# Swapping a maximum with a list, and five small edits, in a four-layer graph kernel

## The chip, the cores and the metric

The kernel runs on 1 core of one Trainium2 chip. The metric is the device time of one execution in microseconds. The kernel before takes 2178.84 us (median of 3 runs, 2177.77 to 2185.17).

## The reference

Eight graphs of 1024 nodes with 128 features and a 0/1 adjacency matrix go through four layers, each `x = x + layer(relu(layernorm(x)), adj)`. Layer 0 takes, for each node, the maximum over the features of its first 25 neighbours (fewer where it has fewer) and multiplies it, beside the node's own features, with a weight matrix. Layers 1 to 3 are graph attention; layer 2 has four heads and a bias, the others one head.

```python
# layer 0
scores = where(adj != 0, -arange(N), -inf); vals, idx = top_k(scores, 25)
feats  = where(vals > -inf, X[idx], -inf);  agg = feats.max(axis=2)
agg    = where(degree <= 25, maximum(agg, 0), agg)
out    = relu(concatenate([X, agg]) @ W + b)
# layers 1 to 3 (per head)
h  = x @ W (+ b in layer 2);  s1 = h @ a1;  s2 = h @ a2
e  = leaky_relu(s1[:, None] + s2[None, :], 0.2)
p  = softmax(where(adj > 0, e, -9e15), axis=-1);  out = p @ h   (elu in layer 1)
```

## The kernel before, in words

All engines are programmed by hand in one block: each has its own list of work and waits on counting semaphores. A batch is one graph, cut into 8 tiles of 128 nodes. The loop `turn(b, ...)` goes over the 8 batches. What it does for batch b (the rest of layer 0, then layers 1, 2 and 3) is interleaved with layer 0 of batch b + 1: mask transposes, ranks, lists, gathers and maxima. The places of these are written in tables at the top of `graph_layers`: a key `(layer, i)` is the step i of a layer, -1 is the place ahead of its attention. Each engine's `beside` runs what stands at its place.

Layer 0 in pieces: `make_codes` (TensorE) and `list_sets` (VectorE, table `LISTS`) make a tile's list of 24 rows to fetch; `gather` (GpSimd, L462 to L471) issues 22 indirect DMAs a tile (15 in batch 0), one for each listed row, into one of three slots; `take_maximum` (VectorE, table `MAXIMA`, L574 to L591) reduces the 22 rows of a slot in two halving steps (L586) and a reduce (L590), whose semaphore frees the slot. GpSimd waits in order: for the tile's list (`index_ready`), then for a free slot (`gather_free`), so the gathers of tile 4 wait for the maximum of tile 1. The last maximum of a batch, tile 7, stands in `turn` (L869), ahead of layer 1 of that batch. The remaining 3 neighbours of each half are found by one-hot matrices: `pick` (L622, VectorE), `unit` (L1303, TensorE) and `fold` (L632, L635, VectorE).

An attention layer: norm (VectorE), transposes and features `wh` (L1393, TensorE, with ScalarE's copies L1099), in layer 2 a bias sum (L724, VectorE), then the largest score: L727, transpose L1429, L731, L733, second small product L1431, L736 to L743. `spread_s1` (L1403, TensorE) writes a head's scores to all partitions in two halves of 512 columns, ahead of the transpose. ScalarE makes exponentials (L1125, L1126, L1133, L1134), splits the weighted features into three bf16 parts with VectorE (L1131, L766, L1138, L773) and makes rough edges from the scores (`rough_edges`, L1092). VectorE makes edges of them with the mask: `split_edges` in layers 1 and 3 (L701, L704), `mark_edges` in layer 2 as a minimum (L713) or, for tiles 4 to 7 of head 0, straight from the scores in PSUM (L715). The constant `ALONE` sets how many tiles of head 0 go through ScalarE. TensorE then sums over edges: layers 1 and 3 have 8 steps of 48 matmuls (L1479), layer 2 has two groups of 8 steps, two heads each, of 72 (L1487, L1492). Step i needs all 8 edge tiles j; its result goes to bank i % 2, is scaled by ScalarE (L1158) and added up for pairs of steps by VectorE (L815 to L835). The heads 2 and 3 of layer 2 get their rough edges between ScalarE's scalings of steps 0 to 6 (`second_group`). `ranks`, `near` and masks of the next batch pass through TensorE and ScalarE between the steps (L1276, L1065, L1264, L1048, L1040).

## Time and profile before

| | |
|---|---|
| median of 3 runs | 2178.84 us |
| the profiled execution | 2178.25 us, of which the span 2176.2 us |
| busy: TensorE, VectorE, ScalarE, GpSimd | 1633.7, 1610.1, 1056.7, 1492.4 us |
| granted TensorE clock, mean | 0.839 of 2.4 GHz |
| gathers | 1352 indirect DMAs of 1102 ns each on GpSimd |

The span runs from the first instruction's start to the last one's end. Busy times are of one execution and are shares of stages with different limits, so they don't say by themselves what bounds the kernel. In a row of the trace the first number is the start in us from the span's start, the second the duration; the text in brackets is the idle time of that engine just before, and who ended it. "issue" there means that the engine waited for nothing that the profile shows.

### The profile page before, as it was taken

Reading aid. Unit: us, or ns where it says so; the run is one execution under the profiler, and the core shown is the slowest. Engines: PE = TensorE matmul, PEld = TensorE weight load, DVE = VectorE, ACT = ScalarE, POOL = GpSimd, SP = SyncE. Lnnn points to the kernel's source line nnn. Section 1 sums busy time; section 2 is a strip of 40 time slices with the busy share of each in tenths; the row PEclk is TensorE's granted clock in tenths of the full one; section 3 lists DMA queues with packets and bytes.
Section 4 is the critical chain, followed back from the end, with each engine's and each line's share of the span. In section 5 each row is a group of like instructions: output and inputs, shape, how many; then the busy total and the mean of one; then the engine's idle time right before and its main releaser. Section 6 shows DMA issues by size and latency. Waiting matters only on the chain.

```text
span 2176.2 us, 49853 instructions
## 1 busy us (share of the span) xinstructions
PE 1633.7 (75%) x20347; PEld 1242.4 (57%) x20389; DVE 1610.1 (74%) x3984; ACT 1056.7 (49%) x2129; POOL 1492.4 (69%) x1366
## 2 busy tenths in 40 slices
PE   3979678877788586887788586886788767874586
PEld 2435547556567466576476465675475655663475
DVE  4897787868877777867877778777878688775554
ACT  3233555535645456535555447534555356433563
POOL 4787776777777777777687777777767777770000
PEclk7989789977989598987899688996889779895797
DMA  6355321333223332333212331233212321220000
GB/s 213 104 188 195 89 69 45 76 92 87 56 55 86 81 78 52 67 99 87 54 45 78 88 87 52 60 88 88 70 48 76 91 77 46 55 57 9 1 3 11
DMA packets 93175, 163.52 MB, mean 75 GB/s; under 512 B 25618, under 2 KB 59028, under 8 KB 90900
## 3 DMA queue, kind: packets, MB, share of 16 engines
q0 software_dynamic: 43264, 88.69, 17.6%
q1 hardware_dynamic: 49684, 71.65, 10.0%
q8 instruction: 161, 2.64, 0.5%
q14 instruction: 66, 0.54, 0.1%
HBM read 139.27 MB, written 20.97 MB: 74 GB/s over the span
## 4 chain that ended last, share of the span: by engine, by line
PE 31%; DVE 28%; POOL 18%; issue 10%; ACT 9%; DMA 2%; SPq 1%; DVEq 0%; POOLq 0%; ACTq 0%
POOL gathered L468 18%; PE ps_acc L1479 8%; ACT edges L1092 3%; PE ps_acc L1303 3%; PE ps_s L1276 3%; PE ps_x L1403 3%; DVE edges L701 3%; DVE edges L704 3%; PE ps_acc L1393 3%; PE ps_acc L1487 3%; DVE part L773 2%; PE ps_s L1303 2%; DVE edges L713 2%; DVE gathered L586 2%; DVE edges L715 2%
## 5 line engine op out<-in xcount | busy, mean ns | idle before, releaser
L468 POOL DMA_INDIRECT gathered<-h_table,index x1352 | 1489.9, 1102 | 471.7 <-issue 409.3
L1479 PE MATMUL ps_acc<-part,edges 128*128 128x129 bf16 x6144 | 420.3, 230 | 138.3 <-DVE edges L704 137.8
L1479 PEld LDWEIGHTS ps_acc<-part,edges 128*128 128x128 bf16 x6144 | 387.7, 102 | 162.2 <-issue 101.1
L1487 PE MATMUL ps_acc<-part,edges 128*128 128x66 bf16 x6144 | 308.1, 198 | 91.4 <-DVE edges L713 84.7
L1158 ACT ACTIVATE cols<-ps_acc,t_neg 128x33 f32<-128x33 f32 (+1 forms) x384 | 126.9, 337 | 498.1 <-PE ps_acc L1479 325.4
L1487 PEld LDWEIGHTS ps_acc<-part,edges 128*128 128x128 bf16 x6144 | 272.1, 101 | 109.3 <-DVE aggT L635 65.4
L1492 PE MATMUL ps_acc<-npart,mask 128*128 128x66 bf16 x3072 | 273.6, 201 | 0.0
L1092 ACT ACTIVATE edges<-ps_x,s_steep 128x1024 bf16<-128x1024 f32 x224 | 235.8, 1119 | 74.6 <-PE ps_x L1403 67.6
L1303 PE MATMUL ps_s<-edges,h_part 128*128 128x512 bf16 x651 | 162.4, 411 | 18.0 <-DVE aggT L632 14.8
L586 DVE TENSOR_TENSOR gathered<-gathered 128x1408 f32<-128x1408 f32 (+3 forms) x128 | 150.9, 1179 | 30.6 <-DMA gathered<-h_table,index 28.4
L713 DVE TENSOR_TENSOR edges<-edges,mask 128x1024 bf16<-128x1024 bf16 x224 | 144.5, 690 | 36.6 <-ACT edges L1092 30.0
L1492 PEld LDWEIGHTS ps_acc<-npart,mask 128*128 128x128 bf16 x3072 | 170.3, 101 | 0.0
L1031 ACT ACTIVATE h<-xc,shift,rstd 128x128 f32<-128x128 f32 x192 | 78.9, 483 | 154.4 <-DVE shift L509 154.4
L815 DVE TENSOR_TENSOR cols<-cols 128x258 f32<-128x258 f32 (+1 forms) x128 | 45.8, 358 | 126.2 <-ACT cols L1158 126.1
L1092 ACT ACTIVATE edges<-ps_s,s_steep 128x1024 bf16<-128x1024 f32 x128 | 137.7, 1207 | 0.0
L1303 PEld LDWEIGHTS ps_s<-edges,h_part 128*128 128x128 bf16 x672 | 68.0, 104 | 105.0 <-issue 24.6
L1158 ACT ACTIVATE cols<-ps_acc,t_pos 128x33 f32<-128x33 f32 (+1 forms) x384 | 126.4, 336 | 0.0
L1316 PE MATMUL ps_x<-ident,h 128*128 128x128 f32 x256 | 72.9, 336 | 65.5 <-ACT h L1031 61.5
L1393 PE MATMUL ps_acc<-wr,hT 128*128 128x131 f32 (+1 forms) x384 | 93.6, 389 | 30.0 <-ACT hT L1082 26.9
L1048 ACT ACTIVATE near<-ps_mask 128x1024 bf16<-128x1024 bf16 x64 | 65.9, 1029 | 99.6 <-PE ps_mask L1264 99.6
L1276 PE MATMUL ps_s<-near,minus_one 128*128 128x256 bf16 x700 | 111.5, 293 | 1.9 <-ACT ranks L1065 1.9
L1099 ACT ACTIVATE wh<-ps_acc 128x131 f32<-128x131 f32 (+1 forms) x192 | 51.9, 282 | 125.2 <-PE ps_acc L1393 125.0
(160 smaller groups left out, 2784.2 us busy)
## 6 DMA issues: line engine op xcount, KB each, us to landing
adj_in<-in_adj_dram SPq DMA_DIRECT2D x64, 512.0 KB
gathered<-h_table,index POOLq DMA_INDIRECT x1352
h_table<-edges SPq DMA_DIRECT2D x16, 1024.0 KB, 6.4
edges<-in_x_dram SPq DMA_DIRECT2D x8, 512.0 KB, 5.1
x_next<-h_table SPq DMA_DIRECT2D x32, 128.0 KB
h<-h_table SPq DMA_DIRECT2D x32, 128.0 KB
x_next<-in_x_dram SPq DMA_DIRECT2D x8, 512.0 KB
out_dram<-xc SPq DMA_DIRECT2D x16, 256.0 KB, 2.6
```

The costliest lines, as they stand in the source:

```text
L468: nc.gpsimd.indirect_dma_start(out=gathered[:, t % SLOTS, k * C:(k + 1) * C], out_offset=None, in_=rows, in_offset=bass.IndirectOffsetOnAx ...
L586: step(nc.vector.tensor_tensor(rows[:, 0:pairs, :], rows[:, 0:pairs, :], rows[:, left - pairs:left, :], ALU.max))
L713: ins = nc.vector.tensor_tensor(edges[:, g, t, :], edges[:, g, t, :], mask[:, t, :], ALU.min)
L1031: nc.scalar.activation(dst[:, t, :], src[:, t, :], ACT.Relu, bias=shift[:, k, t:t + 1], scale=rstd[:, k, t:t + 1]).then_inc(h_ready, 1)
L1092: nc.scalar.activation(edges[:, g, t, :], s1_row(k).rearrange("p a n -> p (a n)"), ACT.Relu, bias=s2_steep[:, at:at + 1], scale=STEEP).the ...
L1158: ins = nc.scalar.activation(halves[:, i % 4, s, g * D1:(g + 1) * D1], acc[:, g, s, :], ACT.Copy, scale=e[:, at:at + 1])
L1276: ins = nc.tensor.matmul(dst[:, r % 2, j % 2 * 2 * P:(j % 2 + 1) * 2 * P].rearrange("p (t n) -> p t n", t=2), minus_one[:, 0:1].to_broadca ...
L1303: ins = nc.tensor.matmul(unit_bank(b, u), h0_part[:, k, j, :], one_hot(b, half, u)[:, j, :], start=(j == k == 0), stop=(j == T - 1 and k = ...
L1393: nc.tensor.matmul(ps_w[t % 2][:, 0:WW], hT[:, t * P:(t + 1) * P], wr[layer][:, :], start=True, stop=True).then_inc(wh_ps, 1)
L1479: ins = nc.tensor.matmul(acc[:, side * D1:(side + 1) * D1], edges[:, 2 * side, j, t * P:(t + 1) * P], part[:, k, at:at + D1], start=(j == ...
L1487: nc.tensor.matmul(acc[:, g * 2 * D1:(g + 1) * 2 * D1], edges[:, g0 + g, j, t * P:(t + 1) * P], part[:, k, at:at + 2 * D1], start=(j == g ...
L1492: ins = nc.tensor.matmul(acc_v[:, :, 1, :], mask[:, j, t * P:(t + 1) * P], npart[:, k, at:at + HG * D1].rearrange("p (h d) -> p h d", h=HG ...
```

## The change

The entries of `MAXIMA` for tile 1 and of `LISTS` for tile 5 change places: the maximum goes from (2, 0) to (2, -1), the list from (2, -1) to (2, 0). At (2, -1) it stands last, behind a fold and two picks. `ALONE` becomes 8: all tiles of head 0 in layer 2 go through ScalarE and end as a minimum on VectorE (L715 is no longer used). TensorE transposes the top score first and spreads the first head's scores in two halves around the second small product; the second head follows. ScalarE takes the exponentials as soon as the first of their inputs is there, then two tiles of rough edges, and the others behind the part copies. The sums of steps 0 and 1 run side by side: for each edge tile j first step 0's matmuls, then step 1's. The mask transposes that stood between the two steps in layers 1 and 3, and the spreading of heads 2 and 3 in layer 2, come behind both. The bias of layer 2 is added by a matmul with one row behind each features matmul, in place of VectorE's sum. `FIRST` becomes a pair `FIRSTS` with the old value 22 for both halves, with helpers that give the same counts; the order of the two buffers of the second half's one-hot matrices is turned round. These last are left out here.

```diff
--- before.py
+++ after.py
@@ -78,7 +79,7 @@
-    ALONE = T // 2
+    ALONE = T
@@ -97,8 +98,8 @@
     CODES = {(1, 5): 4, (2, 10): 6, (3, 6): 8}
-    LISTS = {(1, 0): 3, (1, 6): 4, (2, -1): 5, (2, 11): 6, (3, -1): 7, (3, 6): 8}
-    MAXIMA = {(1, 2): 0, (2, 0): 1, (2, 3): 2, (2, 7): 3, (2, 14): 4, (3, 1): 5, (3, 7): 6}
+    LISTS = {(1, 0): 3, (1, 6): 4, (2, 0): 5, (2, 11): 6, (3, -1): 7, (3, 6): 8}
+    MAXIMA = {(1, 2): 0, (2, -1): 1, (2, 3): 2, (2, 7): 3, (2, 14): 4, (3, 1): 5, (3, 7): 6}
     ONE_HOTS = {(1, 5): (0,), (2, -1): (1, 2), (2, 10): (3,), (2, 12): (4,), (3, -1): (5,)}
...
@@ -720,10 +729,6 @@
                 dve.wait_ge(wh_sb, b * 24 + 8 * layer)
-                if layer == 2:
-                    step(nc.vector.tensor_tensor(wh[:, :, :], wh[:, :, :],
-                                                 b2_all[:, :].unsqueeze(1).to_broadcast([P, T, C + 3 * H]), ALU.add))
-                    step.settle()
                 nc.vector.tensor_reduce(top_s2[:, 0:H], s2.rearrange("p t h -> p h t"), AX.X, ALU.max)\
@@ -744,6 +749,7 @@
                 if layer == 2:
+                    dve.wait_ge(exp_in_ready, b * 6 + 2 * layer)
                     step(nc.vector.tensor_scalar(f2n[:, 0:HT], f2[:, 0:HT], -1.0, None, ALU.mult))
...
@@ -1118,18 +1122,18 @@
                 keep_features(b, layer, 1)
-                act.wait_ge(steep_ready, b * 3 + layer)
                 k = G0[layer]
-                rough_edges(b, k, range(0, 2))
-                act.wait_ge(exp_in_ready, b * 6 + 2 * layer)
+                act.wait_ge(exp_in_ready, b * 6 + 2 * layer - 1)
                 nc.scalar.activation(f1[:, 0:HT], s2_rel[:, 0:HT], ACT.Exp)
...
                   .then_inc(exp_ready, 1)
-                rough_edges(b, k, range(2, 4))
+                act.wait_ge(steep_ready, b * 3 + layer)
+                rough_edges(b, k, range(0, 2))
                 for c in range(CH):
...
                       .then_inc(hi_ready, 1)
+                act.wait_ge(exp_in_ready, b * 6 + 2 * layer)
                 nc.scalar.activation(e1[:, 0:HT], t_neg[:, 0:HT], ACT.Exp, scale=1.0 - SLOPE)
@@ -1137,10 +1141,9 @@
                       .then_inc(mid_ready, 1)
+                rough_edges(b, k, range(2, T if shared(k, T - 1) else ALONE))
                 if layer == 2:
                     rough_edges(b, k + 1, range(T))
-                else:
-                    rough_edges(b, k, range(4, T))
...
@@ -1390,20 +1393,25 @@
                         pe.wait_ge(acc_used, b * NA + A0[layer] + t - 1)
-                    nc.tensor.matmul(ps_w[t % 2][:, 0:WW], hT[:, t * P:(t + 1) * P], wr[layer][:, :],
-                                     start=True, stop=True).then_inc(wh_ps, 1)
+                    ins = nc.tensor.matmul(ps_w[t % 2][:, 0:WW], hT[:, t * P:(t + 1) * P], wr[layer][:, :],
+                                           start=True, stop=(layer != 2))
+                    if layer == 2:
+                        ins = nc.tensor.matmul(ps_w[t % 2][:, 0:WW], one[0:1, 0:1].to_broadcast([1, P]), b2_all[0:1, :],
+                                               start=False, stop=True)
+                    ins.then_inc(wh_ps, 1)
...
-                def spread_s1(g):
+                def spread_s1(g, halves=(0, 1)):
                     k = G0[layer] + g
-                    for half in range(2):
+                    for half in halves:
                         ins = nc.tensor.matmul(s1_row(k)[:, half, :],
...
                                                hT[:, half * 512:(half + 1) * 512], start=True, stop=True)
-                    ins.then_inc(s1_ps, 1)
+                    if halves[-1]:
+                        ins.then_inc(s1_ps, 1)
@@ -1414,22 +1422,24 @@
                         pe.wait_ge(rank_kept, 2 * (b + 1) * T + 12 if layer == 2 else 2 * (b + 2) * T)
-                        unit(b + 1, 0 if layer == 2 else NP)
+                        unit(b + 1, 0 if layer == 2 else NPS[0])
                     features(b, layer, 0)
...
                 features(b, layer, 1)
-                for g in range(min(H, 2)):
-                    if more and g:
-                        pe.wait_ge(unit_used, units(b + 1, 1))
-                    spread_s1(g)
                 pe.wait_ge(top_ready, m + 1)
                 nc.tensor.transpose(ps_small[0:H, 0:P], top_s2[:, 0:H], ident[:, :]).then_inc(top_turned, 1)
+                spread_s1(0, (0,))
                 pe.wait_ge(top_diag_ready, m + 1)
...
                   .then_inc(top_spread, 1)
+                spread_s1(0, (1,))
+                if layer == 2:
+                    if more:
+                        pe.wait_ge(unit_used, units(b + 1, 1))
+                    spread_s1(1)
                 if more and layer == 1:
@@ -1445,6 +1455,34 @@
                 HG = H // GROUPS[layer]
+                def sum_edges(i, j):
+                    t, g0 = i % T, i // T * HG
+                    acc = ps_acc[:, i % 2, 0:2 * HG * D1]
+                    acc_v = acc.rearrange("p (h s d) -> p h s d", h=HG, s=2)
+                    if layer != 2:
+                        for k in range(3):
+                            for side in range(2):
+                                at = j * WJ + side * D1
+                                ins = nc.tensor.matmul(acc[:, side * D1:(side + 1) * D1],
+                                                       edges[:, 2 * side, j, t * P:(t + 1) * P],
+                                                       part[:, k, at:at + D1], start=(j == k == side == 0),
+                                                       stop=(j == T - 1 and k == 2), skip_group_check=True)
+                        return ins
+                    for g in range(HG):
+                        for k in range(3):
+                            at = j * WJ + (g0 + g) * 2 * D1
+                            nc.tensor.matmul(acc[:, g * 2 * D1:(g + 1) * 2 * D1],
+                                             edges[:, g0 + g, j, t * P:(t + 1) * P], part[:, k, at:at + 2 * D1],
+                                             start=(j == g == k == 0), stop=False, skip_group_check=True)
+                    for k in range(3):
+                        at = j * (WJ // 2) + g0 * D1
+                        ins = nc.tensor.matmul(acc_v[:, :, 1, :], mask[:, j, t * P:(t + 1) * P],
+                                               npart[:, k, at:at + HG * D1].rearrange("p (h d) -> p h d", h=HG),
+                                               start=False, stop=(j == T - 1 and k == 2), skip_group_check=True)
+                    return ins
                 for i in range(GROUPS[layer] * T):
@@ -1457,42 +1495,21 @@
                         sage_h(b + 1, 0)
-                    t, g0 = i % T, i // T * HG
-                    n = b * NA + A0[layer] + i
                     if i >= 2:
-                        pe.wait_ge(acc_used, n - 1)
-                    if more and layer == 2 and i < 2:
-                        pe.wait_ge(unit_used, units(b + 1, 2 + i))
-                    acc = ps_acc[:, i % 2, 0:2 * HG * D1]
-                    acc_v = acc.rearrange("p (h s d) -> p h s d", h=HG, s=2)
+                        pe.wait_ge(acc_used, b * NA + A0[layer] + i - 1)
+                    if more and layer == 2 and i == 0:
+                        pe.wait_ge(unit_used, units(b + 1, NPS[0]))
                     for j in range(T):
...
                             pe.wait_ge(nparts_ready, b * (3 * CH) + CH * (layer - 1) + j // TC + 1)
-                        if t == 0:
-                            pe.wait_ge(edges_ready, b * (NG * T) + (G0[layer] + g0 + HG - 1) * T + j + 1)
...
-                    ins.then_inc(acc_ready, 1)
+                        if i % T == 0:
+                            pe.wait_ge(edges_ready, b * (NG * T) + (G0[layer] + i // T * HG + HG - 1) * T + j + 1)
+                        for q in ((0, 1), ())[i] if i < 2 else (i,):
+                            ins = sum_edges(q, j)
+                            if j == T - 1:
+                                ins.then_inc(acc_ready, 1)
                     if layer == 2 and i == 0:
```

## Rows read from the trace of the kernel before

**Rows 1.** The page: busy time, share of the span, instructions of each engine.
```profile
PE 1633.7 (75%) x20347; PEld 1242.4 (57%) x20389; DVE 1610.1 (74%) x3984; ACT 1056.7 (49%) x2129; POOL 1492.4 (69%) x1366
```

**Rows 2.** Waits: who waited for whom: us in total, times, longest.
```profile
POOL gathered L468 <- issue: 409.3, 1343, 0.3
POOL gathered L468 <- DVE agg L590: 38.5, 8, 10.6
...
DVE gathered L586 <- DMA gathered<-h_table,index: 28.4, 7, 11.6
```

**Rows 3.** Windows of seven batches, gathers alone: length, busy, count, clock, DMA share, GB/s.
```profile
208.40:463.00 254.60, 190.56 (x176) 0.87 0.29 73
...
1715.70:1965.50 249.80, 194.36 (x176) 0.83 0.26 62
sum 1757.10, POOL 1345.72; mean POOL 192.25
```

**Rows 4.** Chain of work that ended last, from 1080 to 1220, shares by line.
```profile
by line: POOL gathered L468 70.0%; issue 20.5%; DVE gathered L586 3.5%; DMA gathered<-h_table,index 2.7%; DVE agg L590 2.1%; DVE edges L713 1.7%; POOLq L466 0.0%; DVEq L581 0.0%
```

**Rows 5.** Timeline, VectorE, layer 2 of one batch: the maximum of tile 1.
```profile
1081.97 2.47 DVE L586 TENSOR_TENSOR gathered<-gathered 128x1408 f32<-128x1408 f32 x2
1084.48 1.52 DVE L590 TENSOR_REDUCE agg<-gathered 128x128 f32<-128x768 f32 x1
```

**Rows 6.** Timeline, GpSimd: gathers around the wait for a slot, three batches.
```profile
335.88 1.30 POOL L468 DMA_INDIRECT gathered<-h_table,index  x1 [10.64 <-DVE agg L590]
...
1077.66 0.99 POOL L468 DMA_INDIRECT gathered<-h_table,index  x1 [0.30 <-issue]
...
1837.91 1.38 POOL L468 DMA_INDIRECT gathered<-h_table,index  x1 [2.31 <-DVE agg L590]
```

**Rows 7.** Timeline, VectorE, ahead of layer 2's attention.
```profile
1043.82 0.42 DVE L552 SCALAR_TENSOR_TENSOR codes<-ps_small,code_base 128x256 f32<-128x256 f32 x1
...
1047.91 2.38 DVE L622 TENSOR_SCALAR edges<-ranks 128x4096 bf16<-128x4096 f16 x2
1053.16 1.33 DVE L724 TENSOR_TENSOR wh<-wh,b_all 128x1120 f32<-128x1120 f32 x1 [2.87 <-ACT wh L1099]
```

**Rows 8.** Groups of instructions, whole span: busy us, mean ns, idle before.
```profile
L713 DVE TENSOR_TENSOR edges<-edges,mask 128x1024 bf16<-128x1024 bf16 x224 | 144.5, 690 | 36.6 <-ACT edges L1092 30.0 <-issue 4.6
...
L715 DVE SCALAR_TENSOR_TENSOR edges<-ps_x,wh,mask 128x1024 bf16<-128x1024 f32 x32 | 38.7, 1273 | 0.0
L724 DVE TENSOR_TENSOR wh<-wh,b_all 128x1120 f32<-128x1120 f32 x8 | 10.6, 1326 | 16.2 <-ACT wh L1099 16.2
...
L1341 PE MATMUL ps_s<-b_row,one 1*128 1x128 f32 x128 | 24.9, 350 | 0.0
```

**Rows 9.** Timeline, ScalarE, layer 2: rough edges of head 1, first scaling.
```profile
1065.68 8.13 ACT L1092 ACTIVATE edges<-ps_s,s_steep 128x1024 bf16<-128x1024 f32 x8
...
1082.60 0.29 ACT L1158 ACTIVATE cols<-ps_acc,t_neg 128x33 f32<-128x33 f32 x1 [6.93 <-PE ps_acc L1492]
```

**Rows 10.** Timeline, GpSimd: two gathers under minimums in a row (L713).
```profile
1328.25 0.94 POOL L468 DMA_INDIRECT gathered<-h_table,index  x1 [0.30 <-issue]
...
1349.88 3.90 POOL L468 DMA_INDIRECT gathered<-h_table,index  x1 [0.30 <-issue]
```

**Rows 11.** Timeline, last batch, layer 1: spreading on TensorE, first part copy.
```profile
1985.59 3.62 PE L1403 MATMUL ps_x<-hT,wr 128*128 128x512 f32 x4
...
1993.51 2.03 ACT L1131 ACTIVATE part<-cols 128x1032 bf16<-128x1032 f32 x2
```

**Rows 12.** Timeline, ScalarE, last batch, layer 1: scaling of steps 0 and 1.
```profile
2010.97 0.37 ACT L1158 ACTIVATE cols<-ps_acc,t_neg 128x129 f32<-128x129 f32 x1 [8.80 <-PE ps_acc L1479]
...
2014.77 0.37 ACT L1158 ACTIVATE cols<-ps_acc,t_neg 128x129 f32<-128x129 f32 x1 [3.17 <-PE ps_acc L1479]
```

**Rows 13.** Timeline, VectorE: the last maximum of the run.
```profile
1968.00 2.49 DVE L586 TENSOR_TENSOR gathered<-gathered 128x1408 f32<-128x1408 f32 x2 [11.64 <-DMA gathered<-h_table,index]
```

71 lines of the change are left out of this document (26 added, 45 removed).

## The prediction

> **What bounds the kernel now.** The page comes first, and it misleads: TensorE and VectorE are each busy three quarters of the span, and no engine looks full, GpSimd least of the three (69%) [rows 1]. The waits change that: before 1343 gathers GpSimd idles 0.3 us, which is the issue of the next one and so part of its work; real waiting is only 38.5 us, behind the last step of a maximum (L590) [rows 2]. The reader should turn that round: GpSimd is never idle for long, so it is full. Its windows show it [rows 3]: seven batches of 176 gathers take 1757.1 us from 208.4 to 1965.5; 1345.72 us are gathers, 38.2 us are waits for L590 (38.5 less a gap of 0.3 before 208), and the rest, 373.2 us or 53.3 a batch, is issue. A batch costs 53.3 + 192.25 + 5.5 = 251.0 us.
>
> The other direction is in the same waits: VectorE waits seven times, 28.4 us together, for the last gather of a batch [rows 2]. So each batch closes a loop: maximum of tile 7, then features, layer 1 and the first half of layer 2 up to the maximum of tile 1, then the gathers of tiles 4 to 7, then tile 7 again. The chain over 1080 to 1220 is almost all gathers and their issue [rows 4]. Where the loop leaves GpSimd is plain: the maximum of tile 1 stands at place (2, 0), behind all edges of head 1, starts at 1081.97 and ends at 1086.00 [rows 5]; the slot is only then free. Such waits last from 2.31 to 10.64 us [rows 6].
>
> **The change, part by part.**
>
> *Swap.* The maximum goes ahead to (2, -1), the list of tile 5 back to (2, 0). Now the list starts at 1043.82, a copy of the first one-hot unit follows and then, at 1047.91, two one-hot picks of 2.38 us; VectorE idles 2.87 us before the bias sum at 1053.16 [rows 7]. Without the list the copy waits for its unit on TensorE, but starts no later than now; so the picks end by 1050.3 and the maximum, 2.47 + 1.52 us, by 1054.3, 1.1 us behind the features at the most and rather level with them (1.3 us less work stands behind it). I take 0; if that cover is gone it costs 4.0 us a batch on VectorE's line. The gathers of tile 3 end at 1078.65 [rows 6], so the slot is free some 25 us early and the wait of 38.2 us goes completely. What is queued behind the list now: the gathers of tile 5. Its index would be ready near 1086, while the gathers of tile 4 (22 of 1.4 us) last until about 1110. Nothing waits.
>
> *What is late next.* GpSimd itself. VectorE lengthens gathers: the batch with 10.64 us of waiting has 190.56 us of gathers, the one with 2.31 us has 194.36 [rows 3, 6], 0.46 us for each us no longer waited. I add 0.46 x 5.5 = 2.5: 194.75 us a batch. Bounds: 192.25 (no more than now) and 197.5 (below).
>
> *One head's edges as a minimum.* 32 operations of 1.273 us become 32 of 0.690 [rows 8], and ScalarE gets 32 passes of about 1.02 us (8.13 for eight [rows 9]). VectorE gains 2.3 us a batch. ScalarE now writes the eight tiles of head 1 from 1065.68 to 1073.8 and idles 6.93 us ahead of 1082.60 [rows 9]; 4 + 2 further tiles (two move behind the part copies) are 6.1 us and fill that. Head 1's edges then end within 0.5 us of now, paced by ScalarE. Worth 0, bounds -1 and +4.1 a batch (four tiles fully exposed).
>
> For GpSimd it isn't free. One gather under five such minimums in a row took 3.90 us, others under the same operation 0.94 [rows 10]. Four more a batch cost it between 0 and 4 x 0.69 = 2.8 us; the bias sum of 1.326 us that goes [rows 8] also has two SBUF inputs and gives back between 0 and 1.3. I take them as cancelling; the upper end is 194.75 + 2.8 = 197.5. The Trainium skill ("SBUF — State Buffer", section "Who interferes with whom") says that a VectorE instruction with two SBUF inputs contends with a GpSimd instruction that reads SBUF, and one with at most one, outside the two-port modes, doesn't. By that rule this edit speaks against itself, as the old form read its scores from PSUM; with every new minimum holding a gather back, 7 x 2.8 us, it would come to 2149 + 20 = 2169. The 3.90 us gather agrees with it, the 0.94 us one doesn't.
>
> *Bias on TensorE.* 64 pairs of one-row fp32 matmuls. The nearest are L1341, 24.9 us for 128 [rows 8], 0.39 us a pair. Both halves of the features stretch by about 4 x 0.39 = 1.6 us; in return 1.33 us goes. Net 0 to +1.8 us a batch; in the last batch the first half hides behind the norm, so +0.3.
>
> *Top score first.* In layers 1 and 3 the transpose stands behind 3.62 us of spreading [rows 11]. Put first, only one half (1.8 us) remains ahead of the second small product; the exponentials start 1.6 us earlier. But both score halves must be spread before ScalarE's first two tiles (2 x 1.02 us), and these precede the part copy, now at 1993.51 [rows 11]: that moves by 0.7 us only. In layer 2 likewise 0.6.
>
> *Two sums side by side.* During the edges TensorE sums one step and waits for VectorE. ScalarE gets step 0 at 2010.97 and step 1 at 2014.77 [rows 12]. Side by side, step 1 ends about 0.4 us behind step 0, and what follows is bound by TensorE: 3.4 us in each of layers 1 and 3. In layer 2 ScalarE's tiles of the second group set the pace, so about 0.5, against the 0.3 of the bias: with the 0.6 above, 0.8.
>
> **The sum.** VectorE's line would take 251.0 - 2.8 = 248.2 us a batch without its waits for gathers ((28.4 - 11.6) / 6 = 2.8 in the middle of the run), and this change takes some 4 to 8 from it (4.1 in each of layers 1 and 3, less up to 1.8 for the bias and some 2 for the mask and rank steps that stand between its sums); GpSimd needs 53.3 + 194.75 = 248.05. So GpSimd is the bound, and gains on the other line in the middle of the run turn into a wait at the maximum of tile 7. GpSimd ends at 208.4 + 7 x 248.05 = 1944.8 instead of 1965.5. The last maximum starts 2.5 us after (1968.00 now [rows 13]). From there the last batch takes 2176.2 - 1968.0 = 208.2 us, less 4.1 + 0.8 + 4.1 = 9.0: 199.2. Span 2146.5, and 2.05 around it as now (2178.25 - 2176.2): 2148.5. The median of the runs shown is 0.6 above the profiled run, so 2149 us, 1.4% less.
>
> **Rivals.**
>
> *Lower.* Gathers stay at 192.25 us and the tail gives 12: 2149 - 17.5 - 3 = 2128. For: the long gathers hang on how the two engines fall beside each other. Against: the two batches above.
>
> *The layers give nothing.* Step 1 is not hidden, or its gain is lost in the steps behind. Then the swap alone acts: 2149 + 9 = 2158.
>
> *GpSimd blocked longer.* Four new minimums of head 0 and the eight of head 1, which ScalarE now spaces out, hold back a gather for their whole length: up to 12 x 0.69 = 8.3 us a batch on top of 192.25 + 53.3, 253.9 us: 1985.7 + 2.5 + 199.2 + 2.6 = 2190, slower. It decides from 199 us of gathers a batch. For: the 3.90 us. Against: gathers under eight in a row took 0.94.
>
> *ScalarE's extra tiles are not hidden.* 4.1 us, and 1.8 of bias, 5.9 a batch on VectorE's line with nothing gained in layers 1 and 3: that line alone is 2178.8 - 28.4 (its waits) = 2150.4, plus 8 x 5.9 = 2198, slower. It decides from 3.5 us a batch. Against: the 6.93 us of idle time.
>
> *Another wait takes the old one's place*, so that GpSimd waits again 5 us a batch: 2178.8 - 9 = 2170, at the bound of what can be told.
>
> **How the numbers follow.** Forecast with its bounds 0.70, layers give nothing 0.08, lower 0.09, another wait 0.05, blocked 0.04, ScalarE 0.04. The first, the second and half of the third make 0.8: 2128 to 2170. A measurement can tell about 0.3% (6.5 us). Faster 0.88; same 0.05, from the other wait and a halfway blocked GpSimd; slower 0.07, from the last two.
>
> **What would show it.** GpSimd has no wait for L590 from 208 on, and gathers end near 1945. VectorE's waits for gathers grow from 28.4 to some 50 us. Gathers a batch near 194.75. In the last batch: step 1 reaches ScalarE within 0.5 us of step 0; from the last maximum to the end 199 us. The prediction is wrong if GpSimd waits for another step of VectorE, if gathers a batch exceed 199 us, or if VectorE never waits for the last gather.

## The result, and the profile after

Median of 4 runs 2127.05 us (2121.84 to 2129.42), beside 2179.09 us for the kernel before on the same chip: ratio 0.9753, 95% interval 0.9727 to 0.9778, so 2.5% less where 1.4% was forecast. The time lies 1 us below the predicted range. The profiled execution took 2121.84 us, of which the span is 2120.1 us; that is 5.2 us under the median, while the one of before was 0.6 us under its own.

Line numbers have moved: gathers L478 (before L468), maximum L596 and L600 (L586, L590), top score L732 (L727), minimum of layer 2 L722 (L713), features L1396 (L1393), and L1399 is the new bias matmul.

The page, busy time and then the chain of work that ended last:

```profile
PE 1674.0 (79%) x20517; PEld 1259.4 (59%) x20517; DVE 1585.6 (75%) x3976; ACT 1086.1 (51%) x2161; POOL 1476.2 (70%) x1366
...
PE 30%; DVE 24%; POOL 21%; issue 12%; ACT 11%; DMA 1%; DVEq 0%; ACTq 0%; SPq 0%; POOLq 0%
```

Against [rows 1] TensorE has 40 us more work (the bias), VectorE 25 us less, GpSimd 16 us less, though its instructions are the same 1366. The waits of GpSimd, then those of VectorE (us in total, times, longest):

```profile
POOL gathered L478 <- issue: 410.8, 1348, 0.3
POOL gathered L478 <- DVE index L574: 23.4, 1, 23.4
POOL gathered L478 <- DVE agg L600: 3.1, 3, 1.1
...
DVE cols L821 <- ACT cols L1161: 99.3, 46, 4.6
DVE top_s L732 <- ACT wh L1103: 78.2, 24, 12.5
...
DVE gathered L596 <- DMA gathered<-h_table,index: 4.4, 1, 4.4
```

The 38.5 us of [rows 2] are 3.1 now, as forecast. The 3.1 us stand in another place: three waits of about 1 us before the first gather of a batch, for the maximum of tile 5 at (3, 1), which the prediction named as a sign against it. And VectorE's waits for gathers, forecast to grow from 28.4 to 50 us, fell to 4.4 us, and that once, in the last batch. GpSimd and the line of VectorE and TensorE hardly wait for each other any more: a batch takes both about the same time. Windows of the gathers of the seven full batches, as in [rows 3] (stretch, length, busy, count, clock, DMA share, GB/s):

```profile
204.90:449.10 244.20, 190.86 (x176) 0.89 0.31 76
...
1669.10:1914.95 245.85, 191.45 (x177) 0.86 0.28 65
sum 1710.05, POOL 1332.64; mean POOL 190.38
```

A batch of gathers takes 190.4 us, not 194.75; GpSimd ends at 1915, not 1944.8. Those 30 us are the miss, and the tail takes 3 of them back: from the last maximum (1917.71) to the end are 202.4 us, not 199.2.

For the experiments one more measure is needed: the times at which VectorE takes the top score of each layer. One batch of after with the first row of the next, and the last batch (start, duration):

```profile
1456.25 0.17 DVE L732 TENSOR_REDUCE top_s<-wh 128x1 f32<-128x8 f32 x1 [0.93 <-ACT wh L1103]
1526.60 0.20 DVE L732 TENSOR_REDUCE top_s<-wh 128x4 f32<-128x32 f32 x1 [5.09 <-ACT wh L1103]
1618.75 0.17 DVE L732 TENSOR_REDUCE top_s<-wh 128x1 f32<-128x8 f32 x1 [0.85 <-ACT wh L1103]
1699.12 0.17 DVE L732 TENSOR_REDUCE top_s<-wh 128x1 f32<-128x8 f32 x1 [1.19 <-ACT wh L1103]
...
1936.55 0.17 DVE L732 TENSOR_REDUCE top_s<-wh 128x1 f32<-128x8 f32 x1 [5.66 <-ACT wh L1103]
1997.42 0.21 DVE L732 TENSOR_REDUCE top_s<-wh 128x4 f32<-128x32 f32 x1 [12.46 <-ACT wh L1103]
2074.58 0.17 DVE L732 TENSOR_REDUCE top_s<-wh 128x1 f32<-128x8 f32 x1 [5.66 <-ACT wh L1103]
```

The distances (here 70.3, 92.2 and 80.4 us, and 60.9 and 77.2 in the last batch) are the lengths of layers 1, 2 and 3, each from its own top score to the next one's; layer 3's reaches into the next batch. Their sum is a batch of the line. This table has them for all kernels: means over the second to the sixth batch, then layers 1 and 2 of the last batch, the total waits of GpSimd for a slot (L590, L600) and of VectorE for gathers, and GpSimd's 176 gathers a batch. The indented rows are after with the named thing changed; "four" means four of the minimums, "21" one gather less a tile. The layers are those of the one traced execution: that of after and that of "21 gathers" are the shortest of their four (2121.84 and 2107.95 us), that of "four minimums" the longest (2144.93), so tenths of a microsecond in them, and at "21 gathers" more, can be the execution's.

```
kernel                        L1    L2    L3   batch | last L1, L2 | GpSimd, VectorE wait | gathers | ratio to before
before                       70.4  94.5  85.6  250.6 | 59.4  80.1  |  38.5   28.4         | 192.25  | 1
swap alone                   71.5  94.8  84.2  250.6 | 59.1  80.0  |  48.1    0           | 189.4   | 0.999
sums alone                   66.2  92.7  87.0  246.0 | 55.7  80.3  |  12.8   64.5         | 191.8   | 0.9835
swap and sums                68.1  94.3  82.3  244.7 | 55.8  80.4  |   0.3   27.6         | 191.7   | 0.9758
all but the swap             72.1  92.1  84.9  249.1 | 60.7  77.4  |  41.6   50.5         | 190.2   | 0.9926
AFTER                        72.1  92.1  80.8  245.0 | 60.9  77.2  |   3.1    4.4         | 190.4   | 0.9753
 sums in turn                74.6  93.3  85.2  253.2 | 64.6  80.7  |  54.2    0           | 190.8   | 1.005
 spread before top           70.2  95.0  80.6  245.8 | 59.7  79.9  |   0.3    4.4         | 191.6   | 0.9787
 four minimums               71.7  95.1  80.9  247.7 | 59.8  79.7  |  17.3    1.1         | 190.5   | 0.9806
 bias on VectorE             68.5  91.9  83.2  243.5 | 55.7  77.5  |   0.6   39.1         | 190.7   | 0.9727
 bias on VectorE, four       68.4  95.1  81.6  245.1 | 55.7  78.6  |  13.6    0.9         | 189.4   | 0.974
 bias on VectorE, top in L2  67.1  92.1  85.7  244.9 | 55.7  77.4  |   1.5   56.8         | 191.5   | 0.9723
 21 gathers                  70.4  91.9  80.1  242.3 | 59.9  77.0  |  69.7    0           |         | 0.9751
 bias on VectorE, 21         68.8  91.6  80.9  241.3 | 55.7  77.5  |  58.7    0           |         | 0.958
```

### The profile page after: what moved, and what is told of

It reads as the page before. It is cut to its first block, busy times and chain, and to the rows that moved or that the text cites. A ratio compares the mean times of both kernels' runs of the same rounds, so it can differ in the third digit from the quotient of the medians.

```text
span 2120.1 us, 50183 instructions
## 1 busy us (share of the span) xinstructions
PE 1674.0 (79%) x20517; PEld 1259.4 (59%) x20517; DVE 1585.6 (75%) x3976; ACT 1086.1 (51%) x2161; POOL 1476.2 (70%) x1366
## 4 chain that ended last, share of the span: by engine, by line
PE 30%; DVE 24%; POOL 21%; issue 12%; ACT 11%; DMA 1%; DVEq 0%; ACTq 0%; SPq 0%; POOLq 0%
POOL gathered L478 21%; PE ps_acc L1468 8%; ACT edges L1096 5%; PE ps_x L1410 3%; PE ps_acc L1396 3%; PE ps_s L1279 3%; PE ps_acc L1476 3%; DVE edges L710 3%; DVE edges L713 3%; DVE part L779 2%; PE ps_s L1306 2%; ACT cols L1161 2%; PE ps_acc L1481 1%; PE ps_acc L1399 1%; PE ps_x L1319 1%
## 5 line engine op out<-in xcount | busy, mean ns | idle before, releaser
L478 POOL DMA_INDIRECT gathered<-h_table,index x1352 | 1473.7, 1090 | 437.3 <-issue 410.8
L1468 PE MATMUL ps_acc<-part,edges 128*128 128x129 bf16 x6144 | 399.9, 226 | 105.9 <-DVE edges L713 105.2
L1468 PEld LDWEIGHTS ps_acc<-part,edges 128*128 128x128 bf16 x6144 | 377.9, 101 | 123.4 <-issue 93.0
L1476 PEld LDWEIGHTS ps_acc<-part,edges 128*128 128x128 bf16 x6144 | 273.7, 101 | 65.4 <-DVE aggT L645 29.8
L1096 ACT ACTIVATE edges<-ps_x,s_steep 128x1024 bf16<-128x1024 f32 x256 | 267.5, 1131 | 25.3 <-PE ps_x L1410 24.5
L722 DVE TENSOR_TENSOR edges<-edges,mask 128x1024 bf16<-128x1024 bf16 x256 | 166.6, 691 | 34.6 <-ACT edges L1096 31.0
L596 DVE TENSOR_TENSOR gathered<-gathered 128x1408 f32<-128x1408 f32 (+3 forms) x128 | 150.8, 1178 | 6.6 <-DMA gathered<-h_table,index 4.4
L1396 PE MATMUL ps_acc<-wr,hT 128*128 128x131 f32 (+1 forms) x384 | 108.7, 414 | 28.4 <-ACT hT L1086 26.8
L1161 ACT ACTIVATE cols<-ps_acc,t_pos 128x33 f32<-128x33 f32 (+1 forms) x384 | 130.7, 353 | 0.0
L1319 PE MATMUL ps_x<-ident,h 128*128 128x128 f32 x256 | 74.9, 352 | 63.3 <-ACT h L1037 60.5
L1396 PEld LDWEIGHTS ps_acc<-wr,hT 128*128 128x128 f32 x384 | 77.9, 266 | 56.2 <-ACT hT L1086 26.2
```

What stands on the lines that cost most here:

```text
L478: nc.gpsimd.indirect_dma_start(out=gathered[:, t % SLOTS, k * C:(k + 1) * C], out_offset=None, in_=rows, in_offset=bass.IndirectOffsetOnAx ...
L596: step(nc.vector.tensor_tensor(rows[:, 0:pairs, :], rows[:, 0:pairs, :], rows[:, left - pairs:left, :], ALU.max))
L722: ins = nc.vector.tensor_tensor(edges[:, g, t, :], edges[:, g, t, :], mask[:, t, :], ALU.min)
L1096: nc.scalar.activation(edges[:, g, t, :], s1_row(k).rearrange("p a n -> p (a n)"), ACT.Relu, bias=s2_steep[:, at:at + 1], scale=STEEP).the ...
L1161: ins = nc.scalar.activation(halves[:, i % 4, s, g * D1:(g + 1) * D1], acc[:, g, s, :], ACT.Copy, scale=e[:, at:at + 1])
L1319: ins = nc.tensor.transpose(ps_x[:, half, t % 4 * P:(t % 4 + 1) * P], src[:, t, :], ident[:, :])
```

## The experiments

### The swap by itself, and everything but the swap

```diff
 # the kernel before with
-    LISTS = {(1, 0): 3, (1, 6): 4, (2, -1): 5, ...
+    LISTS = {(1, 0): 3, (1, 6): 4, (2, 0): 5, ...
-    MAXIMA = {(1, 2): 0, (2, 0): 1, ...
+    MAXIMA = {(1, 2): 0, (2, -1): 1, ...
```

> The kernel before with the two table entries swapped and nothing else. Theory A (the wait of GpSimd for the maximum of tile 1 is what the swap frees, and then the line of VectorE and TensorE is the bound): the line takes 248.2 us a batch without its waits for gathers, so the time is 2178.8 - 28.4 = 2150 us; no wait of GpSimd for a maximum over 1 us. Theory B (GpSimd stays the bound, gathers get longer by 2.5 us a batch, as forecast): 2157 us, with VectorE still waiting for the last gather of each batch. Theory C (the swap does little, the other edits made the time): above 2168 us.

Measured: 2174.6 us (10 runs), ratio 0.999, interval 0.997 to 1.0009: no change that can be told. Only the number of theory C was met. Waits of this kernel, GpSimd's and VectorE's:

```profile
POOL gathered L468 <- issue: 408.1, 1339, 0.3
POOL gathered L468 <- DVE agg L590: 48.1, 11, 12.1
...
DVE aggT L644 <- PE ps_x L1330: 30.0, 8, 6.3
...
DVE aggT L632 <- PE ps_s L1303: 15.1, 7, 2.3
```

VectorE no longer waits for a gather at all, and yet a batch of the line is no shorter. Two things took the place of the 28.4 us. L644, which follows the last maximum of a batch, waited 16.3 us before and 30.0 now: about half of the waits for gathers had covered a wait for TensorE (about 1.4 us a batch of 2.8). L632 never waited before; its 15.1 us, some 2.2 a batch ahead of layer 2's attention, are the swap's own, since the list of tile 5 that stood ahead of this copy is gone, and only the bias sum L724 gives part of it back (its wait fell from 16.2 to 7.2 us). That sum had waited 2.87 us in the batch of [rows 7], but 0.2 to 0.6 us in four of the seven batches:

```profile
801.40 1.33 DVE L724 TENSOR_TENSOR wh<-wh,b_all 128x1120 f32<-128x1120 f32 x1 [0.43 <-ACT wh L1099]
...
1303.04 1.33 DVE L724 TENSOR_TENSOR wh<-wh,b_all 128x1120 f32<-128x1120 f32 x1 [0.54 <-ACT wh L1099]
```

The table agrees: layer 1, at whose end the maximum now stands, is 1.1 us longer and layer 3, where the wait for gathers was, only 1.5 shorter. And GpSimd waits again, in another place, the first gather of a batch (end of the row before it at 696.21):

```profile
708.33 1.00 POOL L468 DMA_INDIRECT gathered<-h_table,index  x1 [12.12 <-DVE agg L590]
```

```profile
703.59 2.48 DVE L586 TENSOR_TENSOR gathered<-gathered 128x1408 f32<-128x1408 f32 x2
706.10 1.49 DVE L590 TENSOR_REDUCE agg<-gathered 128x128 f32<-128x768 f32 x1
```

This is the maximum of tile 5 at (3, 1), and VectorE comes to it late because the line is late: it needs 250.6 us a batch here (252 to 253 in the second and third, 249.2 in the next three), the same as before within a tenth. So before, two limits of nearly the same length held the kernel, the loop through the maximum of tile 1 and the line itself. Opening the loop alone does nothing.

> The changed kernel with the swap taken back (maximum of tile 1 at (2, 0), list of tile 5 at (2, -1)), all other edits kept. Theory A and B: the loop from the maximum of tile 7 over the maximum of tile 1 and the gathers of tiles 4 to 7 closes again; up to place (2, 0) the changed kernel needs as long as the kernel before (119.8 us from the maximum of tile 7 against 120.2), so a batch costs 248 to 250 us and the time is 2160 us, with GpSimd waiting 3 to 6 us a batch. Theory C: 2130 to 2140 us.

Measured: 2162.29 us, ratio 0.9926, interval 0.9899 to 0.9954. GpSimd waits 41.6 us in the old place, as theories A and B said. By the medians the other edits alone give 16 us, the swap on top of them 35 us, alone 4: the parts don't add up.

### The bias back on VectorE

```diff
-                                           start=True, stop=(layer != 2))
-                    if layer == 2:
-                        ins = nc.tensor.matmul(ps_w[t % 2][:, 0:WW], one[0:1, 0:1].to_broadcast([1, P]), b2_all[0:1, :],
-                                               start=False, stop=True)
+                                           start=True, stop=True)
...
                 dve.wait_ge(wh_sb, b * 24 + 8 * layer)
+                if layer == 2:
+                    step(nc.vector.tensor_tensor(wh[:, :, :], wh[:, :, :],
+                                                 b2_all[:, :].unsqueeze(1).to_broadcast([P, T, C + 3 * H]), ALU.add))
+                    step.settle()
```

> The changed kernel with the bias of layer 2 added by VectorE as before, all other edits kept. Theory A (VectorE's line is the bound, 245.2 us a batch, and the bias on TensorE costs it 5.5 us of features for 1.3 us of sum): the line falls to 241 us a batch and GpSimd is the bound with 244; the last batch gains 2.4 us: 2116 to 2121 us against 2127. Theory B (GpSimd is the bound already): only the last batch gains, and each gather under the sum gets longer again, 2125 to 2128 us.

Measured: 2120.62 us (2114.79 to 2121.33), ratio 0.9727, interval 0.9697 to 0.9757. The number is that of theory A, whose gain in the last batch (2.4 us) was too small. The interval overlaps that of after (0.9727 to 0.9778), so the totals do not tell the two apart. The traces do in one place: layer 1 of the last batch, which no gather disturbs, takes 55.7 us instead of 60.9. The new matmuls in after, one batch, second half of the features:

```profile
1031.16 0.83 PE L1396 MATMUL ps_acc<-wr,hT 128*128 128x140 f32 x2 [0.69 <-ACT hT L1086]
1031.92 0.83 PE L1399 MATMUL ps_acc<-b_all,one 1*128 1x140 f32 x2
...
1036.50 0.83 PE L1399 MATMUL ps_acc<-b_all,one 1*128 1x140 f32 x2
```

and the same features before, which have eight matmuls there:

```profile
1050.35 2.46 PE L1393 MATMUL ps_acc<-wr,hT 128*128 128x140 f32 x8 [0.69 <-ACT hT L1082]
```

6.17 us (1031.16 to 1037.33) instead of 2.46, both at the lower of TensorE's two levels (granted 0.50 and 0.52 of 2.4 GHz). A matmul with one row takes as long as one with 128, and a pair of them adds (6.17 - 2.46) / 4 = 0.93 us here; at the higher level, first halves of the middle batches, four tiles take 3.43 us instead of 1.52, 0.48 a pair. Over the span the groups say the same (busy us, mean ns):

```profile
L1399 PE MATMUL ps_acc<-b_all,one 1*128 1x140 f32 x128 | 44.0, 435 | 0.0
L1396 PE MATMUL ps_acc<-wr,hT 128*128 128x140 f32 x128 | 43.4, 433 | 6.3 <-ACT hT L1086 6.3
```

The first half of the features isn't hidden in the last batch either. After it TensorE turns the second half, L1319 in after and L1323 here:

```profile
1981.64 0.84 PE L1396 MATMUL ps_acc<-wr,hT 128*128 128x140 f32 x2 [0.84 <-ACT hT L1086]
1988.66 1.54 PE L1319 MATMUL ps_x<-ident,h 128*128 128x128 f32 x4 [0.85 <-ACT h L1037]
```

```profile
1984.16 2.51 PE L1400 MATMUL ps_acc<-wr,hT 128*128 128x140 f32 x8 [0.80 <-ACT hT L1090]
1988.14 1.54 PE L1323 MATMUL ps_x<-ident,h 128*128 128x128 f32 x4 [1.47 <-ACT h L1041]
```

From the first row to the second are 7.02 us in after and 3.98 here, 3.0 us more. With 3.7 us in the second half, less the 1.33 us of the sum, this makes 5.4 us, about the 5.2 of the table.

In this kernel GpSimd is the bound: VectorE waits 39.1 us for gathers.

### One gather less a tile

```diff
-        return FIRST_0 if is_first(b) else FIRSTS[t // (T // 2)]
+        return FIRST_0 if is_first(b) else FIRSTS[t // (T // 2)] - 1
```

> The changed kernel with 21 instead of 22 gathers for each tile from batch 1 on: the last of the fetched rows is left out of the maximum, so the result lacks it. Theory A (VectorE's line is the bound): GpSimd gets 8 x 1.39 = 11 us a batch free and the time hardly moves, 2120 to 2127 us. Theory B (GpSimd is the bound): 7 x 11 = 78 us less, until the other line stops it, below 2100 us.

Measured: 2119.33 us (2107.95 to 2133.67), ratio 0.9751, interval 0.9701 to 0.9801. Eight gathers a batch less, some 11 us of GpSimd's time, go into GpSimd's waits (69.7 us, from 3.1) and not into the total. The four times lie 26 us apart, but all are above the 2100 us of theory B. The line of the traced execution, the shortest of the four, is 242.3 us a batch, 2.7 less than in after. The shorter maxima (L596 143.3 us busy instead of 150.8) save 0.9 of it; TensorE's granted clock was 0.865 against 0.856, and the rest is open. So in after the line is at the bound too.

> The kernel after with the bias on VectorE and 21 gathers a tile in place of 22; the last fetched row of each tile is left out of the maximum, so the output differs. GpSimd's batch falls by some 11 us to 233. Theory A (with the bias on VectorE the line needs 242.4 us a batch less 2.8 for the shorter maxima, 239.6, and GpSimd with 243.7 was the bound): 2120.6 - 7 x 4 = 2093, and GpSimd waits some 7 us a batch. Theory B (GpSimd far above the line): 2050 or less. If the line was the bound in that run already: only the maxima, 2120.6 - 20 = 2101.

The same edit on top of the bias edit. Measured: 2094.05 us (2092.34 to 2098.35), ratio 0.958, interval 0.9559 to 0.9601, the number of theory A. One gather less is worth 27 us by the medians, 32 by the ratios, where GpSimd is the bound and VectorE waits for it 39.1 us; in after, where it waits 4.4 us, it is worth 8 by the medians and nothing by the ratios. The waits of VectorE told which. And with 21 gathers in both, the bias on VectorE is worth 25 us (2119.33 to 2094.05), the clearest price of the bias matmuls in a total.

### The sums one after the other

```diff
-                        for q in ((0, 1), ())[i] if i < 2 else (i,):
+                        for q in (i,):
```

> The kernel after, but the sums of steps 0 and 1 one after the other again. Theory A (since the swap, the line of VectorE and TensorE is the bound at 245.3 us a batch, GpSimd's 176 gathers with their issue take 243.7 to 244): the predicted gains of 3.4 us in layers 1 and 3 and 0.5 in layer 2 come back on that line, some 6 us a batch: 2127 + 8 x 6 = 2175, near the swap alone (2174.6), and GpSimd waits some 6 us a batch. Theory B (GpSimd is the bound, the line has room): under 2140, the loss turns into shorter waits for gathers. If the side-by-side sums gave nothing: 2127.

Measured: 2192.92 us, ratio 1.005, interval 1.0033 to 1.0067: 0.5% longer than the kernel before and outside both theories (2175, or under 2140), with GpSimd waiting as theory A said. The side-by-side sums are worth 2.5, 1.2 and 4.4 us in the three layers, 8.1 us a batch, and 8 x 8.1 = 65 us is the whole difference to after. Predicted were 3.4, 0.5 and 3.4. ScalarE's scalings in layer 1 of the last batch show the mechanism. With the sums in turn, steps 0, 1 and 2 reach ScalarE 4.13 and 2.77 us apart:

```profile
2019.45 0.37 ACT L1161 ACTIVATE cols<-ps_acc,t_neg 128x129 f32<-128x129 f32 x1 [6.79 <-PE ps_acc L1468]
...
2023.58 0.37 ACT L1161 ACTIVATE cols<-ps_acc,t_neg 128x129 f32<-128x129 f32 x1 [3.50 <-PE ps_acc L1468]
...
2026.35 0.37 ACT L1161 ACTIVATE cols<-ps_acc,t_neg 128x129 f32<-128x129 f32 x1 [2.15 <-PE ps_acc L1468]
```

in after 0.55 and 3.12 us, 3.2 us less in all:

```profile
1960.43 0.37 ACT L1161 ACTIVATE cols<-ps_acc,t_neg 128x129 f32<-128x129 f32 x1 [6.80 <-PE ps_acc L1468]
...
1960.98 0.37 ACT L1161 ACTIVATE cols<-ps_acc,t_neg 128x129 f32<-128x129 f32 x1
...
1964.10 0.37 ACT L1161 ACTIVATE cols<-ps_acc,t_neg 128x129 f32<-128x129 f32 x1 [2.49 <-PE ps_acc L1468]
```

Part of the 8.1 us may have come by way of the clock: with the sums in turn the mean granted clock is 0.826 instead of 0.856, and TensorE is busy 1723.5 us instead of 1674.0 with the same 20517 instructions. No run separates the two.

### Scores spread before the top score

```diff
                 features(b, layer, 1)
+                spread_s1(0)
+                if layer == 2:
+                    ...
+                    spread_s1(1)
                 pe.wait_ge(top_ready, m + 1)
```

> The kernel after, but the scores are spread ahead of the transpose of the top scores in every layer again. The prediction put this part at 0.7 us in layers 1 and 3 and 0.6 in layer 2. Theory A (the line is the bound): 2 us a batch, 2127 + 16 = 2143. Theory B (GpSimd is the bound): 2127 to 2130. If the exponentials are not on the path at all (the part copy waits for the score tiles either way): 2127 too, and then the distance between the top scores of two layers is unchanged, which tells it from B.

Measured: 2134.91 us, ratio 0.9787, interval 0.9771 to 0.9803. In total 8 us dearer, between the two theories, but the layers say something else than the forecast: layer 2 loses 2.9 us, layer 1 gains 1.9, layer 3 stays. Top first is worth nothing in layer 3 and costs time in layer 1.

> The kernel after with the bias on VectorE, and the top scores first only in layer 2; in layers 1 and 3 the scores are spread ahead of the transpose as before. In the run with all spread first layer 1 took 1.2 us less in the last batch and 2.0 us less in the others. Theory A (there GpSimd is the bound once the bias is back on VectorE, with 243.7 us a batch): only the last batch gains, 2120.6 - 1 = 2119 to 2120. Theory B (the line is still the bound): 2120.6 - 8 x 2 = 2105.

The bias on VectorE, and top first in layer 2 only. Measured: 2124.99 us, ratio 0.9723, interval 0.9702 to 0.9745, the same as with top first everywhere (0.9727). The last batch has 55.7 us in layer 1 either way, where theory A had expected 1 us less; in the middle batches layer 1 is 1.4 us shorter (67.1 against 68.5). So the loss of the last batch exists only beside the bias matmuls, that of the middle ones without them too. GpSimd is the bound (56.8 us of VectorE's waits). In the last batch of after, TensorE's granted clock over layer 1 was 0.72, in the kernel with the scores spread first 0.76; whether the clock explains the 1.2 us is open.

### Four tiles of the minimum back

```diff
-    ALONE = T
+    ALONE = T // 2
```

> The kernel after, but four of the eight tiles of the head in question are built by VectorE from PSUM as before, with one input in SBUF, and four as minimums of two inputs in SBUF. The prediction put this part at 0 (bounds -1 and +4.1 us a batch). If 0: 2119 to 2135. If ScalarE's extra tiles were exposed: 2127 - 8 x 2 = 2110 or less. For the gathers: if each of the four minimums held a gather back for its length, gathers a batch fall from 190.4 by up to 2.8 to 187.6 us; if it depends on where they fall beside each other, they stay within 1 us of 190.4 or rise. Since the line is the bound, less gather time should not show in the total.

Measured: 2141.22 us (2136.89 to 2144.93), ratio 0.9806, interval 0.9788 to 0.9825: outside the 2119 to 2135 of "worth 0", 12 us slower than after by the ratios and 14 by the medians, and the intervals do not meet. Layer 2 grows by 3.0 us, the line to 247.7. VectorE's rows in layer 2 of this kernel:

```profile
1061.36 4.84 DVE L724 SCALAR_TENSOR_TENSOR edges<-ps_x,wh,mask 128x1024 bf16<-128x1024 f32 x4
1066.12 1.47 DVE L645 TENSOR_TENSOR aggT<-aggT,ps_acc 128x512 f32<-128x512 f32 x2
1067.50 5.04 DVE L722 TENSOR_TENSOR edges<-edges,mask 128x1024 bf16<-128x1024 bf16 x8
```

and in after:

```profile
1058.44 3.77 DVE L722 TENSOR_TENSOR edges<-edges,mask 128x1024 bf16<-128x1024 bf16 x6
1062.47 0.69 DVE L722 TENSOR_TENSOR edges<-edges,mask 128x1024 bf16<-128x1024 bf16 x1 [0.25 <-ACT edges L1096]
1063.47 0.69 DVE L722 TENSOR_TENSOR edges<-edges,mask 128x1024 bf16<-128x1024 bf16 x1 [0.31 <-ACT edges L1096]
```

With four tiles from PSUM VectorE runs head 1 in one go and never waits for ScalarE: it sets the pace. With eight minimums it catches up with ScalarE only for the last two tiles, 0.56 us of waiting. Counted from layer 2's top score, the last edge of head 1 is ready after 26.1 to 26.5 us in three batches of after and after 28.1 here, so the shorter operations give 1.6 to 2.0 of the 2.3 us. ScalarE's first scaling comes 27.0 to 27.5 us after the top score in after and 29.8 to 30.5 here, 2.4 to 3.0 later batch by batch. The rest lies in TensorE's sums. In the batch shown they meet the lower level of the clock for 6.8 us here (from 1065.1), and for 3.4 in after (from 1059.6).

The other half of the expectation held here: gathers take 190.5 us a batch with four minimums and 190.4 with eight. The Trainium skill ("SBUF — State Buffer", section "Who interferes with whom") lets a VectorE instruction with two SBUF inputs contend with GpSimd where that reads SBUF, and these gathers read their index there. The traces agree that there is such a cost. Two rows of before (GpSimd, then VectorE):

```profile
1349.88 3.90 POOL L468 DMA_INDIRECT gathered<-h_table,index  x1 [0.30 <-issue]
```

```profile
1349.67 3.09 DVE L713 TENSOR_TENSOR edges<-edges,mask 128x1024 bf16<-128x1024 bf16 x5
```

The gather ends 1.02 us after the five minimums, as if it had waited for all of them and then taken its 0.94. Over all 1352 gathers of after, the 367 that meet no TENSOR_SCALAR and no sum or product of two SBUF inputs on VectorE take 0.94 us in the mean and at most 1.10; the 744 that meet a TENSOR_TENSOR with both inputs in SBUF take 1.17 us in the mean and up to 3.90, together 171 us over 0.94 each. These are minimums, halving steps of maxima (L596) and part splits alike. But the cost depends on how they meet: other gathers under minimums in a row take 0.94 us [rows 10], and what four minimums a batch more cost is 0.1 us (after against this kernel) or 1.3 us (190.7 against 189.4, with the bias on VectorE), not the 2.8 of their whole length. Why some gathers are held and others not stays open.

> The kernel after with two parts undone: bias summed by VectorE and four of the eight tiles built from PSUM. With the bias alone on VectorE it took 2120.6 us, and there VectorE waits for gathers again (39.1 us), so GpSimd is the bound. If the minimums lengthen the gathers by up to 2.8 us a batch, this goes to 2120.6 - 20 = 2101; if they do not, 2120 to 2125 (VectorE pays 0.58 us more for each of four tiles, hidden behind the wait for gathers).

Measured: 2126.54 us, ratio 0.974, interval 0.9723 to 0.9758. Of the price of the four tiles only 3 to 6 us show (by the ratios or the medians), since with the bias on VectorE GpSimd was the bound; layer 2 again takes 95.1 us instead of 91.9.

### What is left: swap and sums

```diff
-    ALONE = T
+    ALONE = T // 2
...
                 features(b, layer, 1)
+                spread_s1(0)
...
```

With the bias sum back on VectorE as above. ScalarE's new order (exponentials ahead of its first two tiles) is left in.

> The kernel after with three parts undone: bias on VectorE, four tiles from PSUM, scores spread ahead of the transpose. What is left is the swap and the two sums side by side. In the runs so far, undoing the minimums alone cost 3.3 us in layer 2 and undoing the top scores first alone cost 3.6 us there, while all parts together gained only 3.0 there. Theory A (in layer 2 these two parts gain only together; the one without the other gains nothing): this run costs no more than the run with the first two parts undone: 2120 to 2130. Theory B (the parts add up): 8 x 3 us more, 2150.

Measured: 2131.95 us, ratio 0.9758, interval 0.9737 to 0.978: theory A, if 2 us above its window, and the ratio of the whole change (0.9753). Layer 2 is at 94.3 us, no longer than with one of its two parts (95.1, 95.0). So top first and the minimum shorten layer 2 only together, by 2.2 to 3.2 us.

> The run with the swap and the side-by-side sums, without the swap: maximum of tile 1 behind the edges of head 1 again, so what is left of the change is the side-by-side sums. It closes a table of two by two: neither 2178, swap alone 2175, both 2132. Theory A (before, a batch is a loop through the maximum of tile 1 at (2, 0), 251.0 us, of which the sums shorten only the part in layer 1, by 2.2 us; the tail gains 7): 2178 - 7 x 2.2 - 7 = 2156, GpSimd still waits some 5 us a batch and VectorE's waits for gathers grow beyond 28.4 us. Theory B (each part alone is worth what it is worth beside the other, 43 us for the sums): 2135. Theory C (the sums are worth nothing without the swap): 2170 or more.

The last edit on the maximum and the list put back as well. Measured: 2141.96 us (2140.72 to 2148.45), ratio 0.9835, interval 0.9801 to 0.9868: between the three theories, 14 us below A. GpSimd's waits, then two gathers that waited:

```profile
POOL gathered L478 <- DVE agg L600: 12.8, 7, 6.8
```

```profile
331.97 0.94 POOL L478 DMA_INDIRECT gathered<-h_table,index  x1 [6.85 <-DVE agg L600]
...
1810.18 0.94 POOL L478 DMA_INDIRECT gathered<-h_table,index  x1 [4.43 <-DVE agg L600]
```

The wait behind tile 1 went in the middle batches although the maximum stands at (2, 0): layer 1 lies inside the loop, and it is 4.2 us shorter than before, not the 2.2 I had put in. Only the first full batch and the last still wait. The table of two by two is then: neither 1, swap 0.999, sums (with ScalarE's order) 0.9835, both 0.9758. The sums alone bring two thirds, the swap alone nothing, and on top of the sums the last third. The sums alone are also faster than everything but the swap (0.9926), although that kernel has the sums too: its layer 1, which holds layer 2's features and lies in the loop, takes 72.1 us instead of 66.2. Of these 5.9 the bias matmuls explain 3.3 (71.7 against 68.4 with four minimums in both); the rest is open.

## Why the prediction was right and wrong

**GpSimd's wait.** Right: the 38.2 us for the maximum of tile 1 go completely, and the list of tile 5 holds nothing back. Its worth was misread. The prediction took it for 5.5 us a batch of a kernel bound by one loop; the swap alone gives 0.1%.

**The swap on VectorE's line, worth 0.** Too low by about 1 us a batch. The cover of 2.87 us was read from one batch; in four of seven it was 0.2 to 0.6 us, and with the swap alone layer 1 is 1.1 us longer.

**VectorE's line of 248.2 us.** This step failed. It took the waits for gathers (2.8 us a batch) off the batch of 251.0, as if nothing stood behind them. With those waits gone, the wait for TensorE at L644 grew by about half of them, the swap's own cost came on top, and the line alone takes 250.6 us. The 4 to 8 us that the edits were to take off it are 5.6 (250.6 to 245.0). That this size fits is partly luck, since its terms don't: the sums gave more, the bias cost more, and the minimums with the top score first gave some 2 to 3 us.

**Gathers of 194.75 us.** The mis-sized term, and the miss in the total. It took from two batches that gathers lengthen by 0.46 us for each us no longer waited, and took the present 192.25 as the lowest they can be. Measured are 190.4 with 3.1 us of waits, 189.4 with the swap alone (48.1 us of waits), 191.7 with swap and sums (0.3 us): the length does not follow GpSimd's waits, but which VectorE instructions the gathers lie beside. 7 x 4.35 = 30 us. The rival "Lower" had the direction, but with 192.25 as its end it stopped at 2128. With the measured 190.4 and a little waiting a batch of GpSimd is 244.3 us, and the line's is 245.0, so the two meet within 1 us.

**"GpSimd is the bound", VectorE's waits growing to 50 us.** Wrong: they fell to 4.4 us, a single wait, and one gather less a tile brought little or nothing in after. The line of VectorE and TensorE was at the bound as well.

**The bias on TensorE.** Mis-sized: 0.39 us a pair came from L1341, a matmul into 128 columns at whatever clock it had; L1399 takes 0.69 us a pair over the span, and at the low level a pair adds 0.93. Forecast were +0.3 us in the last batch, and it is 5.2 (60.9 to 55.7), of which 3.0 are the first half that was to hide behind the norm and did not. In the others it is 2.6 (71.7, 95.1, 80.9 with four minimums against 68.4, 95.1, 81.6 with the bias on VectorE as well). These 4.9 us too many are more than the 3.2 by which the tail fell short (5.8 us given, not 9.0).

**The minimums, worth 0.** Wrong: 3.0 us in layer 2, beside top score first. The step took ScalarE as the pacer of head 1; VectorE was. Of the 2.8 us of gathers a batch, 20 in total, that the prediction weighed against it, the two pairs of runs show 0.1 and 1.3.

**Top score first.** In layers 1 and 3, 0.7 us each forecast; layer 3 shows nothing and layer 1 a loss of 1.4 to 1.9 in the middle batches. In layer 2, 0.6 forecast, 2.9 measured, but only beside the minimums.

**Sums side by side.** Right in mechanism and nearly in size: 7.3 us a batch forecast, 8.1 measured, an unknown part of it by the clock; step 1 comes 0.55 us behind step 0 where 0.5 was the mark.

Put together by the prediction's own sum: start of GpSimd 3.5 us earlier, gathers 30.4 less, waits and issue 4 more, tail 3.2 longer, profiled run to median 4.6 more: 2149 - 22 = 2127. On the line errors partly cancelled: it was put 2.4 us a batch too fast and the bias too cheap, and the edits in layer 2 were put too low.

## What to carry to other kernels

Waiting time of an engine for a transfer is no full reserve of that line: ask what stands behind each such wait, since another may be hidden there; here it was half. Read the cover of a moved operation from every batch, not from one. Where two engines wait for each other in turn, the limits can be of nearly the same length, so that an edit that lifts one of them brings nothing by itself; judge edits by undoing each from the full version and by a table of two by two, not by adding up single gains. Before a sum is moved to TensorE, take the price from a matmul of the same output width and type, at the clock level of that place.

The version to keep has the bias on VectorE: 2120.62 us, ratio 0.9727, against 0.9753 for after; in the total the two are hardly apart, but from the last maximum to the end it takes 198.1 us instead of 202.4, and a second kernel of this kind had 0.9723.

## What the runs showed that I had not expected

A float32 matmul with a single row (1x140) costs what the one with 128 rows costs, 435 against 433 ns. The same 176 gathers a batch take between 189.4 and 192.3 us as a mean over a kernel, with nothing changed in them. What they take over 0.94 us each falls nearly whole on those that meet a TENSOR_TENSOR with both inputs in SBUF (171 us in after) or a TENSOR_SCALAR (29 us), out of 203.
